# Spiking attention: weights and biases centred over the outputs, and spikes taken in one comparison

**Profile.** How to read it: one execution, slowest core, us unless ns; L and a number is a source line. 1 busy time by engine, 2 the same in 40 slices (tenths; PEclk the granted TensorE clock), 3 DMA queues, 4 the chain that set the end, 5 groups by cost and what they waited for, 6 DMA issues and landing times.

```text
span 217.1 us, 4420 instructions; the slowest of 8 cores (212.1 to 217.1 us)
## 1 busy us (share of the span) xinstructions
PE 197.1 (91%) x1524; PEld 180.5 (83%) x1524; DVE 170.8 (79%) x533; ACT 107.6 (50%) x265; POOL 99.8 (46%) x106
## 2 busy tenths in 40 slices
...
DMA packets 5240, 9.25 MB, mean 43 GB/s; under 512 B 698, under 2 KB 1850, under 8 KB 5218
## 3 DMA queue, kind: packets, MB, share of 16 engines
...
## 4 chain that ended last, share of the span: by engine, by line
PE 57%; DVE 12%; issue 2%; POOL 2%; ACT 1%; DMA 1%; DVEq 0%; ACTq 0%
PE bank L392 53%; PE bank L1229 2%; DVE gw L886 2%; DVE hid L1048 1%; DMA raw<-in_w 1%; DVE x L1241 1%; DVE h_buf L1081 1%; PE bank L508 1%; POOL w_lo L1284 1%; DVE astats L869 1%; DVE gw L863 1%; ACT s_buf L1042 0%; ACT h_hi L1087 0%; DVE x_own L1241 0%; PE bank L679 0%
## 5 line engine op out<-in xcount | busy, mean ns | idle before, releaser
L392 PE MATMUL bank<-xT_hi,w_hi 128*128 128x256 f32 x184 | 55.7, 303 | 2.3 <-DVE hid L1048 1.7
L392 PE MATMUL bank<-xT_lo,w_hi 128*128 128x256 f32 x184 | 51.6, 281 | 0.0
L392 PE MATMUL bank<-xT_hi,w_lo 128*128 128x256 f32 x184 | 51.4, 279 | 0.0
L1172 ACT ACTIVATE hid<-bank,cols 128x256 f32<-128x256 f32 x96 | 38.9, 476 | 18.0 <-PE bank L392 17.6
L1194 POOL TENSOR_TENSOR h_lo<-hid,h_hi 128x512 fp32r<-128x512 f32 x21 | 27.9, 1327 | 40.9 <-DVE h_hi L1184 40.9
L392 PE MATMUL bank<-h_hi,w_hi 128*128 128x256 f32 x140 | 41.3, 295 | 0.9 <-POOL h_lo L1096 0.8
L392 PE MATMUL bank<-h_hi,w_lo 128*128 128x256 f32 x140 | 39.5, 282 | 0.0
L392 PE MATMUL bank<-h_lo,w_hi 128*128 128x256 f32 x140 | 39.5, 282 | 0.0
L392 PEld LDWEIGHTS bank<-xT_hi,w_hi 128*128 128x128 f32 x184 | 34.7, 188 | 5.5 <-DVE hid L1048 4.2
L392 PEld LDWEIGHTS bank<-xT_hi,w_lo 128*128 128x128 f32 x184 | 34.8, 189 | 0.2 <-issue 0.2
L392 PEld LDWEIGHTS bank<-xT_lo,w_hi 128*128 128x128 f32 x184 | 34.6, 188 | 0.1
...
## 6 DMA issues: line engine op xcount, KB each, us to landing
...
```

Of the source, the lines that this page charges most:

```text
L392: return nc.tensor.matmul(dst, lhsT, rhs, start=start, stop=stop)
L1172: nc.scalar.activation(half_of(hid[:, G % 4, :], k), half_of(UP[G % 2], k), ACT.Silu, bias=cols[:, t:t + 1]).then_inc(m_silu, 1)
```

**Old kernel.**

| | us |
|---|---|
| median of three runs | 217.64 (217.51 to 218.85) |
| the profiled execution | 218.88 |
| its span on the slowest core, core 5 | 217.1 |
| spans of the eight cores | 212.1 to 217.1 |
| busy on that core: TensorE / VectorE / ScalarE / GpSimd | 197.1 / 170.8 / 107.6 / 99.8 |

**Reference program.**

```python
def layer_norm(x, g, b):
    mu = jnp.mean(x, axis=-1, keepdims=True)
    var = jnp.mean((x - mu) ** 2, axis=-1, keepdims=True)
    return (x - mu) * jax.lax.rsqrt(var + EPS) * g + b

Q = lif(layer_norm(query @ Wq.T + bq, gq, betaq), 1.0)   # lif(x, v) = spike(x - v)
K = lif(layer_norm(query @ Wk.T + bk, gk, betak), 1.0)
V = lif(layer_norm(query @ Wv.T + bv, gv, betav), 1.0)
...
hamming = q_sum + jnp.swapaxes(k_sum, 2, 3) - 2.0 * qk
attn = Dh - hamming + log_pe_bias(N, N)[None, None]
out = jnp.einsum('bhlm,bhmd->bhld', attn * scale, V)
out = lif(out, 0.5)
out = out.transpose(0, 2, 1, 3).reshape(B, N, D)
out = lif(layer_norm(out @ Wo.T + bo, go, betao), 1.0)
```

**Patch.** The query, key, value and output weights are centred over their outputs by a matmul with the matrix `centre` (identity less 1/128), and the four bias rows by two VectorE instructions, so that the mean over outputs is zero before the norm and is no longer subtracted. The comparison `(x - mu) / sd * g + beta >= 1` becomes `(1 - beta) * sd <= g * u`: sd comes from a power of 0.5 in place of -0.5, 1 - beta is made once, g * u is two wide multiplications per half, and one instruction per tile and matrix multiplies and compares. Spikes of query and key are 0 and 1 in place of -0.5 and 0.5; the halves are taken off by four more matmuls and in the copy of the query. Two more tensors are set at the start, and the layout of four weights in memory is turned on the host. The order of the steps is made anew on all engines; of those lists only a few lines are shown.

```diff
@@ -60,8 +60,7 @@
 C_HEAD = C_GATE + 2 * E
 NCONST = C_HEAD + P
 NCOLS = H1 + E + 1
-R_BIAS, R_G, R_BETA = 0, 3 * P, 6 * P
-R_BO, R_GO, R_BETAO = 9 * P, 10 * P, 11 * P
+R_BIAS, R_G, R_BETA = 0, 4 * P, 8 * P
 R_GB, R_SC = 12 * P, 12 * P + E
...
-FIRE_STEPS = [("bias 0", 1), ("stats 0", 3), ("bias 1", 1), ("stats 1", 3), ("moments", 3 * T + 1), ("scale", 3 * T), ("shift", 3 * T),
-              ("spikes", 3)]
+FIRE_STEPS = [("bias 0", 1), ("stats 0", 3), ("bias 1", 1), ("stats 1", 3), ("moments", 3 * T), ("variance", 1), ("scaled 0", 1),
+              ("scaled 1", 1), ("spikes", 3 * T)]
 FIRE_V = ends(FIRE_STEPS)
 LOOK_T = ["kv", "qT", "near", "out", "project"]
-LOOK_V = ends([("heads", 1), ("fire", 1), ("bias", 1), ("stats", T), ("moments", T + 1), ("scale", T), ("shift", T), ("add", 1)])
+LOOK_V = ends([("heads", 1), ("fire", 1), ("bias", 1), ("stats", T), ("moments", T), ("variance", 1), ("scaled", 1), ("spikes", T), ("add", 1)])
...
-        ["stats", "moments"], ["bias 0", "stats 0", "stats 1", "moments", "scale"],
-        ["bias", "stats", "moments", "scale", "shift"], ["stats", "moments", "norm"], [""] * IDLE_EARLY]
+        ["stats", "moments"], ["bias 0", "stats 0", "stats 1", "moments", "scaled 1"],
+        ["bias", "stats", "moments", "scaled", "spikes"], ["stats", "moments", "norm"], [""] * IDLE_EARLY]
...
-    down1.1:18 sum1.1:3 down1.1:19-21 sum1.1:4-5 down1.1:22-24 sum1.1:6 own.0:0 fire.0:6 sum1.1:7 norm.9:0-2 fire.0:7
...
-    fire.1:0-7 own.0:1 look.0:0-7 norm.10:0-3 down1.2:0 route.6:0-2 down1.2:1-2 route.6:3-4 down1.2:3-4 route.6:5-6
...
+    down1.1:7-8 own.0:0 sum1.1:0 fire.0:0-2 down1.1:9-11 fire.0:3-4 down1.1:12-13 fire.0:5 down1.1:14 sum1.1:1
...
+    down1.1:15 fire.0:6 down1.1:16 fire.0:7 down1.1:17-18 sum1.1:2 down1.1:19 sum1.1:3 down1.1:20-21 sum1.1:4
...
+    down1.1:22 sum1.1:5 down1.1:23-24 sum1.1:6 fire.0:8 sum1.1:7 norm.9:0-2 fire.1:0-8 own.0:1 look.0:0-8 norm.10:0-3
...
+    down1.2:0 route.6:0 down1.2:1-3 route.6:1-2 down1.2:4-5 route.6:3-6 down1.2:6-7 route.6:7 down1.2:8-11 route.6:8
...
         def fire_gpsimd(pool, c, k):
-            pool.wait_ge(fires[c]["vector"], FIRE_V["moments"])
-            power(arstd[:, c, :], amom[:, c]).then_inc(fires[c]["gpsimd"], 1)
+
+            if c == 0:
+                pool.wait_ge(set_up, 6)
+            pool.wait_ge(fires[c]["vector"], FIRE_V["variance"])
+            nc.gpsimd.tensor_tensor(arstd[:, c, :], var[:, c, :], half[:, :], ALU.pow).then_inc(fires[c]["gpsimd"], 1)
 
         def fire_vector(dve, c, k):
             v, pre, step = fires[c]["vector"], pre_spikes(c), FIRE_STEPS[k][0]
             if step.startswith("bias"):
 
                 t = int(step[-1])
+                if c == 0 and t == 0:
+                    dve.wait_ge(rows_done, len(ROWS_V))
                 dve.wait_ge(norms[c]["gpsimd"], (NORM_OF_SPIKES + c) // HALVES + 1)
                 dve.wait_ge(fires[c]["tensor"], t + 1)
                 nc.vector.scalar_tensor_tensor(out=pre[:, t, :], in0=fire_bank(c, t)[:, 0:3 * P], scalar=rstd[:, c, t:t + 1],
@@ -871,28 +883,24 @@
                 for q in range(3 * T):
                     dve.wait_ge(v, FIRE_V[f"stats {q // 3}"] - 2 + q % 3)
                     nc.vector.bn_aggr(amom[:, c, q, :], astats[:, c, q, :]).then_inc(v, 1)
-                dve.wait_ge(v, FIRE_V["stats 1"] + 3 * T)
-                nc.vector.tensor_scalar(amom[:, c, :, 1], amom[:, c, :, 1], EPS, None, ALU.add).then_inc(v, 1)
-            elif step in ("scale", "shift"):
-
-                if step == "shift":
-                    dve.wait_ge(fires[c]["gpsimd"], 1)
-
-                for j, (q, t) in enumerate((q, t) for q in (1, 2, 0) for t in range(T)):
-                    n, part = 3 * t + q, pre[:, t, cut(q)]
-                    at = (R_G if step == "scale" else R_BETA) + q * P
-                    if step == "shift":
-                        dve.wait_ge(v, FIRE_V["scale"] - 3 * T + j + 1)
-                    nc.vector.scalar_tensor_tensor(
-                        out=part, in0=part, scalar=amom[:, c, n, 0:1] if step == "scale" else arstd[:, c, n:n + 1],
-                        in1=rows[:, at:at + P], op0=ALU.subtract if step == "scale" else ALU.mult,
-                        op1=ALU.mult if step == "scale" else ALU.add).then_inc(v, 1)
-            else:
-                s = spk[:, c * T:(c + 1) * T, :]
-                for j, q in enumerate((1, 2, 0)):
-                    dve.wait_ge(v, FIRE_V["shift"] - (2 - j) * T)
-                    nc.vector.tensor_scalar(s[:, :, cut(q)], pre[:, :, cut(q)], 1.0, None if q == 2 else 0.5, ALU.is_ge,
-                                            *([] if q == 2 else [ALU.subtract])).then_inc(v, 1)
+            elif step == "variance":
+                dve.wait_ge(v, FIRE_V["moments"])
+                nc.vector.tensor_scalar(var[:, c, :], amom[:, c, :, 1], EPS, None, ALU.add).then_inc(v, 1)
+            elif step.startswith("scaled"):
+                t = int(step[-1])
+                nc.vector.tensor_tensor(pre[:, t, :], pre[:, t, :], rows[:, R_G:R_G + 3 * P], ALU.mult).then_inc(v, 1)
+            else:
+
+                if c == 0:
+                    dve.wait_ge(level_done, 1)
+                dve.wait_ge(v, FIRE_V["scaled 1"])
+                dve.wait_ge(fires[c]["gpsimd"], 1)
+                for q in (1, 2, 0):
+                    for t in range(T):
+                        nc.vector.scalar_tensor_tensor(
+                            out=spk[:, c * T + t, cut(q)], in0=rows[:, R_BETA + q * P:R_BETA + (q + 1) * P],
+                            scalar=arstd[:, c, 3 * t + q:3 * t + q + 1], in1=pre[:, t, cut(q)],
+                            op0=ALU.mult, op1=ALU.is_le).then_inc(v, 1)
 
 
 
@@ -900,10 +908,12 @@
             done, step = look["tensor"], LOOK_T[k]
             if step in ("kv", "qT"):
                 for c in range(HALVES):
-                    pe.wait_ge(fires[c]["vector"], FIRE_V["spikes"] - (1 if step == "kv" else 0))
+                    pe.wait_ge(fires[c]["vector"], FIRE_V["spikes"] - (T if step == "kv" else 0))
             if step == "kv":
                 for t in range(TT):
-                    last = mm(SIDE[0][:, 0:P], spk[:, t, P:2 * P], spk[:, t, 2 * P:3 * P], t == 0, t == TT - 1)
+                    mm(SIDE[0][:, 0:P], spk[:, t, P:2 * P], spk[:, t, 2 * P:3 * P], t == 0, False)
+                for t in range(TT):
+                    last = mm(SIDE[0][:, 0:P], minus_half[:, :], spk[:, t, 2 * P:3 * P], False, t == TT - 1)
             elif step == "qT":
 
                 for t in range(T):
@@ -955,11 +965,11 @@
 
         def look_scalar(act, _, k):
             act.wait_ge(look["tensor"], 2)
-            nc.scalar.activation(qT_own[:, :], half_of(FIRE, 0), ACT.Copy).then_inc(look["scalar"], 1)
+            nc.scalar.activation(qT_own[:, :], half_of(FIRE, 0), ACT.Copy, bias=-0.5).then_inc(look["scalar"], 1)
 
         def look_gpsimd(pool, _, k):
-            pool.wait_ge(look["vector"], LOOK_V["moments"])
-            power(arstd[:, 0, 0:T], amom[:, 0, 0:T]).then_inc(look["gpsimd"], 1)
+            pool.wait_ge(look["vector"], LOOK_V["variance"])
+            nc.gpsimd.tensor_tensor(arstd[:, 0, 0:T], var[:, 0, 0:T], half[:, 0:T], ALU.pow).then_inc(look["gpsimd"], 1)
 
         def look_vector(dve, _, k):
             v, pt = look["vector"], look["tensor"]
@@ -972,31 +982,32 @@
                                         ALU.mult, ALU.is_ge).then_inc(v, 1)
             elif k == 2:
                 dve.wait_ge(pt, 5)
-                nc.vector.tensor_tensor(so, half_of(FIRE, 0).rearrange("p (t c) -> p t c", c=P), rows_of(R_BO, P, T),
+                nc.vector.tensor_tensor(so, half_of(FIRE, 0).rearrange("p (t c) -> p t c", c=P), rows_of(R_BIAS + 3 * P, P, T),
                                         ALU.add).then_inc(v, 1)
             elif k == 3:
                 dve.wait_ge(v, LOOK_V["bias"])
                 for t in range(T):
                     nc.vector.bn_stats(astats[:, 0, t, :], so[:, t, :]).then_inc(v, 1)
             elif k == 4:
-                moments(dve, v, LOOK_V["stats"] - T, astats[:, 0], amom[:, 0], EPS, T)
-            elif k in (5, 6):
-                scale = k == 5
-                if not scale:
-                    dve.wait_ge(look["gpsimd"], 1)
-                for t in range(T):
-                    if not scale:
-                        dve.wait_ge(v, LOOK_V["scale"] - T + t + 1)
-                    at = R_GO if scale else R_BETAO
+                for t in range(T):
+                    dve.wait_ge(v, LOOK_V["stats"] - T + t + 1)
+                    nc.vector.bn_aggr(amom[:, 0, t, :], astats[:, 0, t, :]).then_inc(v, 1)
+            elif k == 5:
+                dve.wait_ge(v, LOOK_V["moments"])
+                nc.vector.tensor_scalar(var[:, 0, 0:T], amom[:, 0, 0:T, 1], EPS, None, ALU.add).then_inc(v, 1)
+            elif k == 6:
+                nc.vector.tensor_tensor(so, so, rows_of(R_G + 3 * P, P, T), ALU.mult).then_inc(v, 1)
```

(114 more changed lines are left out.)

45 lines of the change are left out of this document (39 added, 6 removed).

**Effect.** Change in run time: -3.3%.

| | before | after |
|---|---|---|
| median of the runs on the same chip, us | 218.25 | 211.26 (210.36 to 211.59) |
| ratio, with its 95% interval | | 0.9674 (0.9623 to 0.9725) |
| spans of the eight cores in the profiled execution, us | 212.1 to 217.1 | 205.9 to 209.6 |
| the profiled execution, us | 218.88 | 211.37 |

What follows compares the result with a forecast made beforehand. It took the attention, where one half's work stands alone, to be bound by a chain of waits through VectorE. Its terms summed as 217.6 - 0.9 - 0.6 + 0.2 = 216.3 us, range 213.6 to 218.8 us.

Steps and rivals of the forecast that it cites:

- the new lists counted as zero: Step orders on all engines: no term in the sum, named as the uncertainty; up to about 220 us if they add waits.
- The term of the second half's spikes: Second half's attention: spikes done about 1 us earlier, less 0.1 us for more matmuls, so 0.9 us gained.
- two multiplications and six compares: Second half's spikes on VectorE: about 1.2 us and 1.66 us, so spikes done after about 2.9 us.
- The power: Second half's spikes on GpSimd: 0.74 us, taken from the output norm, fitting under the wide multiplications.
- the four extra matmuls: First product of the second half's spikes: 0.35 us on TensorE, partly under the last two compares, 0.1 us taken off.
- from the output bias to norm 10: Output norm: the multiplication goes under the power, which ended last there already, so nothing was counted.
- The term of the first half: First half's spikes, among VectorE's work for the expert layer: fewer instructions, 0.6 us of the 1 us gained.
- The cost of the centring: Scan and load stage: centring biases and weights adds some microseconds of work, mostly beside TensorE; 0.2 us lost.
- The way down through the clock: TensorE clock: a new order sparing the slow stretch, 4.1 us between cores 5 and 4, would bring about 213 us.

**Why the prediction was wrong.**

**The main cause.** The lists of steps made the gain, not the arithmetic. With the old arithmetic in the new order the kernel took 212.17 us beside 218.77 us of before (0.9719 of it); with the new arithmetic in the old order 220.08 us (1.0059 of it); with both 211.26 us beside 218.25 us (0.9674 of it). In the new order TensorE more often found its operands ready and its banks free. `hid` and `h_buf` are VectorE's two products of a mixture's hidden layer, `scores_sum` the sum of the scan's scores; with the arithmetic unchanged, TensorE's waits for these three ahead of the second half's spikes went from 5.8 us to 1.0 us on core 4 (over the eight cores they lay between 4.4 and 5.8 us before, and between 0.5 and 1.3 us in that run), and the time between its 1210 weight loads from 24.2 to 17.7 us. With the new arithmetic in the old order these waits stayed at 4.9 to 5.5 us. Below, stretches are named by marks that stand in every trace: ScalarE's copy of the transposed rows, once for each norm. Norm 4 is the first of the second mixture, norm 8 and norm 9 stand ahead of the spikes of the first and the second half, norm 10 ahead of the last layer.

**The step that failed: the new lists counted as zero, with uncertainty on both sides.** The prediction summed the arithmetic (0.9 + 0.6 - 0.2 = 1.3 us) and took the orders as spread around it; only a spared stretch of low clock was named as a way down, to 213 us, which itself lay outside the range stated, 213.6 to 218.8 us. The orders were worth about 6 us (6.6 us by the medians, 6.1 us by the marks). What could have been read beforehand was the size of what a better order can take: TensorE, the engine that the chain follows for most of the span, waited on engines that were not full. VectorE was busy 79% of the span, so it had room for the same work at other times, and what stood in front in its list set when TensorE got its operand. One such wait, from the timeline of core 0 of the kernel before, in the second mixture (rows of other engines left out):

```profile
100.87 0.38 ACT L1042 ACTIVATE s_buf<-bank 128x256 f32<-128x256 f32 x1 [1.37 <-PE bank L392]
...
101.20 0.60 DVE L481 TENSOR_SCALAR xn<-x,mom,rstd 128x128 f32<-128x128 f32 x2 [0.18 <-POOL rstd L434]
...
101.72 0.41 DVE L1048 TENSOR_TENSOR hid<-bank,s_buf 128x256 f32<-128x256 f32 x1
...
102.05 0.68 DVE L1081 TENSOR_TENSOR h_buf<-bank,hid 128x512 f32<-128x512 f32 x1
102.78 0.50 PE L392 MATMUL bank<-gT,spread 128*128 128x256 f32 x2 [0.51 <-DVE h_buf L1081]
```

`s_buf` was written at 101.25 us. The norm's `xn` of the next layer stood in front of `hid` in VectorE's list, so `hid` began at 101.72 us, `h_buf` behind it, and TensorE, whose own list had the next spreading matmul there, into the bank that `h_buf` reads, was idle for 0.51 us. The Trainium skill states the rule behind this: in "PSUM — Partial Sum Buffer", section "Engine vs sequencer instructions", the queues of ScalarE, VectorE and GpSimd are strictly first in, first out, and matmuls keep their program order. By that rule, the trace agrees: `hid` waited 0.47 us with its operand from ScalarE ready. That this one step of the list caused this one wait is read from the trace and wasn't tried alone; what was tried is the whole stretch. With the second mixture's lists alone replaced, TensorE's listed waits there went from 1.8 us (core 4) to 0.2 us (core 0) and the stretch from norm 4 to norm 9 from 95.3 to 93.1 us in the median of the cores; the fastest core of before took 94.0 us. With the first mixture's lists alone replaced, the start up to norm 4 went from 70.2 to 68.6 us and nothing changed behind it. So the gain is gathered stage by stage; it does not come from one place.

**The term of the second half's spikes: forecast 0.9 us, measured 0.2 us.** The new instructions were sized nearly right: two multiplications and six compares took 1.02 and 1.67 us, for 1.2 and 1.66 us forecast. Two sizes were off. The power was taken from the output norm's row, 0.74 us for two columns, and thought to be covered by the multiplications. The row for six columns stood in the same trace, core 5 of the kernel before, which covered its 1.35 us under six instructions of 1.66 us:

```profile
174.15 1.35 POOL L434 TENSOR_TENSOR arstd<-amom,small 128x6 f32<-128x6 f32 x1 [3.77 <-DVE amom L875]
```

In the kernel after it took 1.56 us, and VectorE sat idle for 0.81 us. And the four extra matmuls cost 0.31 us (1.35 for 1.04 us), for 0.1 us forecast, since the chain runs through the transposed query behind them. So the products began 3.01 us after the variance (163.14 to 166.15 us) where they had begun 3.70 us after it (174.07 to 177.77 us); 0.69 us saved, 0.31 us lost in the matmuls, and 0.16 us lost from the output bias to norm 10 (6.24 to 6.40 us), where the forecast had counted nothing: the power took 0.80 us for 0.73 us, and from its start to the next VectorE instruction it was 0.91 us for 0.77 us. That leaves the 0.2 us between 17.71 and 17.51 us. The same 0.2 us shows with the new arithmetic in the old order (17.48 us).

**The term of the first half: forecast 0.6 us, measured 0.57 us.** In the new order, with the old and the new arithmetic, norm 8 to norm 9 took 23.74 and 23.17 us. That the number came out is in part luck: the forecast gave no working for it, and in the old order the same arithmetic was worth 0.06 us there (21.79 and 21.73 us).

**The cost of the centring: forecast 0.2 us.** In the new order it is 0.2 us up to norm 4 (68.1 and 68.3 us), which isn't settled, as the cores of the kernel after lie between 67.0 and 70.0 us there. In the old order, with its steps put in by hand, it was 1.2 us (70.2 and 71.4 us), which took back more than the arithmetic gave. How much of this is the work and how much its place in that list stays open. With these three terms the arithmetic is worth about 0.6 us by the marks (0.2 + 0.57 - 0.2), where 1.3 us was forecast.

**The way down through the clock** didn't come about. The mean granted clock of the eight cores was 0.964 to 0.981 after and 0.959 to 0.998 before, and the kernel was still faster. In the attention of core 5 after, the granted clock was 0.81 and the stretch took 17.51 us, at 1.00 before 17.71 us. On cores where it was 0.73 or 0.74 the same stretch took 19.3 to 20.0 us, in both kernels.

**Open:** which engine's list makes the gain, as the four were replaced together in every run; TensorE's own new order isn't told apart from VectorE's. Open too is what the third mixture's lists give by themselves. Behind the second mixture the kernel that kept the old lists there took 213.88 us and the kernel after 211.26 us, but the seam between the two orders may cost time of its own, so these 2.6 us are rather an upper bound. With the second mixture's lists alone replaced, the stretch from the start to norm 4 took 1.8 us longer than before.
